# Window attention: where the band mask is added to the scores

## What was changed

The mask product goes, with its bf16 tiles; each score product starts its own part of the bank. VectorE adds the mask (f32) as it moves scores to SBUF, and takes the maximum and adds it there, in place. TensorE may write a bank again when the first of the three passes has read it.

```diff
-        ident16 = sb("ident16", [P, P], BF16)
-        mask16 = sb("mask16", [P, NK], BF16)
+        sc_read = sem("sc_read")
 ...
                 def shifted(n, odd, pair):
-                    for g in pair:
-                        v.wait_ge(sc_full[g], n + 1)
-                        nc.vector.tensor_reduce(nmax[:, g, :], PS[:, g, 0:SPAN].rearrange("p (i k) -> p i k", i=GROUP),
-                                                AX.X, ALU.max, negate=True)
-                    v.drain()
                     if not is_first(n, 2):
                         v.wait_ge(sc_turned, QUADS * (n - 1))
                     for g in pair:
+                        v.wait_ge(sc_full[g], n + 1)
                         nc.vector.tensor_tensor(sc[:, odd, g, :, :], PS[:, g, 0:SPAN].rearrange("p (i k) -> p i k", i=GROUP),
+                                                mask[:, :].unsqueeze(1).to_broadcast([P, GROUP, NK]), ALU.add
+                                                ).then_inc(sc_read, 1)
+                    v.drain()
+                    for g in pair:
+                        nc.vector.tensor_reduce(nmax[:, g, :], sc[:, odd, g, :, :], AX.X, ALU.max, negate=True)
+                    v.drain()
+                    for g in pair:
+                        nc.vector.tensor_tensor(sc[:, odd, g, :, :], sc[:, odd, g, :, :],
                                                 nmax[:, g, :].unsqueeze(2).to_broadcast([P, GROUP, NK]), ALU.add
                                                 ).then_inc(sc_ready, 1)
 ...
                 def scores(n, m, slot):
-                    for g in range(QUADS):
-                        if not is_first(n):
-                            pe.wait_ge(sc_ready, QUADS * (n - 1) + (g + 1))
-                        nc.tensor.matmul(PS[:, g, 0:SPAN].rearrange("p (i k) -> p i k", i=GROUP), ident16[:, :],
-                                         mask16[:, :].unsqueeze(1).to_broadcast([P, GROUP, NK]), start=True, stop=False)
                     for i in range(GROUP):
 ...
                         for g in range(QUADS):
+                            if i == 0 and not is_first(n):
+                                pe.wait_ge(sc_read, QUADS * (n - 1) + (g + 1))
                             quad = slice(g * QUAD, (g + 1) * QUAD)
                             done = nc.tensor.matmul(PS[:, g, i * NK:(i + 1) * NK], q[quad, slot, b0, :, :].rearrange("p e t -> p (e t)"),
-                                                    kpad[quad, slot, t:t + NK], start=False, stop=(i == GROUP - 1))
+                                                    kpad[quad, slot, t:t + NK], start=True, stop=True)
```

More of the change, by code:

```diff
@@ L829, in _ @@
                 pool.wait_ge(loaded, LOADS)
-                pool.tensor_copy(ident16[:, :], ident[:, :]).then_inc(made, 1)
-                pool.tensor_copy(mask16[:, :], mask[:, :]).then_inc(made, 1)
                 for e in range(2):
@@ L834, in _ @@
                     pool.tensor_scalar(wo[:, e, :], w[:, 3, :], par[:, 2 + e:3 + e], None, ALU.mult).then_inc(made, 1)
-                pool.wait_ge(made, 10)
+                pool.wait_ge(made, 8)
                 norm.pool(pool, 0)
@@ L842, in _ @@
                 banks.open(v)
-                v.wait_ge(made, 10)
+                v.wait_ge(made, 8)
                 norm.vector(v, 0)
@@ L932, in _ @@
             def _(act):
-                act.wait_ge(made, 10)
+                act.wait_ge(made, 8)
                 def projected(b, name, slot, it, p, last):
@@ L1026, in _ @@
                 pe.wait_ge(loaded, LOADS)
-                pe.wait_ge(made, 10)
+                pe.wait_ge(made, 8)
                 pe.wait_ge(free[0], 1)
```

## The computation

```python
HEADS, WINDOW = 8, 16
q = Wq x + bq ; k = Wk cond + bk ; v = Wv cond + bv        # pointwise over channels
k, v padded by 8 on the left and 7 on the right
dots = jnp.einsum('bhdt,bhdtw->bhtw', qh, k_win) * scale
attn = jax.nn.softmax(dots, axis=-1)
out = jnp.einsum('bhtw,bhdtw->bhdt', attn, v_win)
return Wo out + bo                                         # added to x
```

## Where the time went without the edit

| | |
|---|---|
| time, median of 3 | 4775.07 us (4765.2 to 4778.28) |
| the profiled execution: its time, its span | 4773.62 us, 4771.8 us |
| busy over the span: PE, DVE, ACT | 4384.1, 2508.8, 1804.5 us |
| window attention, 805 to 1441 us: PE, DVE, ACT busy | 564.04, 382.98, 353.12 us |
| granted TensorE clock in that stretch | 0.96 |

### Its profile

How to read it: one execution, slowest core, us unless ns; L and a number is a source line. 1 busy time by engine, 2 the same in 40 slices (tenths; PEclk the granted TensorE clock), 3 DMA queues, 4 the chain that set the end, 5 groups by cost and what they waited for, 6 DMA issues and landing times. The chain is left out here.

```text
span 4771.8 us, 59023 instructions
## 1 busy us (share of the span) xinstructions
PE 4384.1 (92%) x19986; PEld 2471.9 (52%) x19986; DVE 2508.8 (53%) x5785; ACT 1804.5 (38%) x3443; POOL 110.2 (2%) x158
## 2 busy tenths in 40 slices
PE   8999997988887999895999999999999997998898
PEld 4555554666653444363565656565656553444444
DVE  4455554666551221128948484848484805887222
ACT  2333342555550000027737363737373602332000
POOL 0000000000000000000000000000000000000111
PEclk9999998999998999997999999999999998999999
DMA  3011001111113111142343445353544443443321
GB/s 129 27 40 36 30 31 48 46 57 56 51 41 117 47 45 53 59 162 102 112 176 140 176 140 189 136 187 137 183 140 164 151 149 114 146 146 105 115 79 66
DMA packets 111786, 492.86 MB, mean 103 GB/s; under 512 B 12369, under 2 KB 14290, under 8 KB 95186
## 3 DMA queue, kind: packets, MB, share of 16 engines
q1 hardware_dynamic: 111570, 489.97, 29.1%
HBM read 414.43 MB, written 50.33 MB: 97 GB/s over the span
## 5 line engine op out<-in xcount | busy, mean ns | idle before, releaser
L1803 PE MATMUL g_ps<-g_ring,g_xT 128*128 128x344 f32 x2048 | 601.4, 454 | 66.2 <-DVE g_s L1615 66.2
L1819 PE MATMUL g_ps<-g_ring,g_sT 128*128 128x512 f32 (+1 forms) x1408 | 610.0, 593 | 0.6
L1763 PE MATMUL g_ps<-g_ring,g_xT 128*128 128x344 f32 x2048 | 597.3, 454 | 9.2 <-DMA g_ring<-in_w_gate 8.5
L1803 PEld LDWEIGHTS g_ps<-g_ring,g_xT 128*128 128x128 f32 x2048 | 387.7, 191 | 264.8 <-issue 69.2
L1763 PEld LDWEIGHTS g_ps<-g_ring,g_xT 128*128 128x128 f32 x2048 | 390.0, 191 | 217.1 <-issue 15.9
L1681 ACT ACTIVATE g_spare_act<-g_high,g_small 128x1504 bf16<-128x1504 uint16 x256 | 394.1, 1540 | 206.1 <-DVE g_small L1581 123.3
L1681 ACT ACTIVATE g_spare_act<-g_low,g_small 128x1504 bf16<-128x1504 uint16 x256 | 394.3, 1541 | 118.8 <-DVE g_small L1581 104.8
L1819 PEld LDWEIGHTS g_ps<-g_ring,g_sT 128*128 128x128 f32 (+1 forms) x1408 | 265.6, 190 | 332.2 <-issue 330.6
L1554 DVE TENSOR_SCALAR_CACHE_REDUCE g_spare<-g_low,g_small 128x1248 uint16<-128x1248 uint16 x256 | 376.9, 1510 | 17.4 <-issue 4.6
L1554 DVE TENSOR_SCALAR_CACHE_REDUCE g_spare<-g_high,g_small 128x1248 uint16<-128x1248 uint16 x256 | 376.7, 1509 | 9.1 <-issue 1.1
L593 PE MATMUL a_ps<-a_wqkv,a_xT 128*128 128x512 f32 x768 | 339.3, 595 | 0.0
(11 more groups left out here) (232 smaller groups left out, 5363.9 us busy)
## 6 DMA issues: line engine op xcount, KB each, us to landing
g_ring<-in_w_gate SPq DMA_DIRECT2D x64, 1376.0 KB, 6.1
g_ring<-in_w_up SPq DMA_DIRECT2D x64, 1376.0 KB, 5.8
g_ring<-in_w_down SPq DMA_DIRECT2D x80, 1024.0 KB, 4.8
c_vf<-c_vf SPq DMA_DIRECT2D x64, 256.0 KB, 3.8
a_xn<-in_x SPq DMA_DIRECT2D x16, 512.0 KB, 3.9
a_xr<-in_x SPq DMA_DIRECT2D x16, 512.0 KB, 3.5
x<-a_xr SPq DMA_DIRECT2D x16, 512.0 KB, 2.9
w_xn<-x SPq DMA_DIRECT2D x16, 512.0 KB, 3.9
```

Of the source, the lines that this page charges most:

```text
L1763: last = nc.tensor.matmul(PS[:, 4 + n % 4, 0:WIDE], xT[:, 2 * half + p, c, :], ring[:, b % RING, c * WIDE:(c + 1) * WIDE], start=(c == 0), ...
L1803: last = nc.tensor.matmul(PS[:, 4 + n % 4, 0:WIDE], xT[:, 2 * half + p, c, :], ring[:, b % RING, c * WIDE:(c + 1) * WIDE], start=(c == 0), ...
L1819: last = nc.tensor.matmul(PS[:, 2 * p + h, :], sT[0:q, p, c, :], ring[0:q, g % RING, col:col + BANK], start=(c == 0), stop=(c == len(IC) - 1))
```

## Timing with the edit

The edit cost 0.58% of the run time.

| | before | after |
|---|---|---|
| time, median | 4775.07 us (5 runs, 4765.2 to 4784.99) | 4800.61 us (5 runs, 4798.68 to 4805.39) |
| span of the profiled execution | 4771.8 us | 4798.8 us |
| DVE busy over the span | 2508.8 us | 2617.9 us |
| PE busy over the span | 4384.1 us | 4365.7 us |

The kernel became slower by 25.5 us, a ratio of 1.0058 with a 95% interval of 1.0039 to 1.0076. Its window attention stage ends later by about that much: the last output projection starts at 1463.67 us, where before it started at 1436.24.

A forecast was written before the change was run, and what follows sets the result against it. TensorE was taken as close to the bound in window attention, held at two places of every batch. 4775 us + 38 lost to the later copy - 21 for mask products = 4792; predicted 4791 us, range 4762 to 4812.

The forecast's parts named there:

- The gain, forecast as 21 us: Window attention, TensorE: removing four mask products a group counts for only two groups of four, 16 x 2 x 0.65 = 21 us.
- a wait for ScalarE (third group): Third group of each batch: ScalarE's chain fixes when the keys are ready, so its wait eats the 0.65 us saved.
- VectorE's copy (fourth): Fourth group: the output projection's wait for VectorE's copy of the mixed values, 1.7 us before, eats the 0.65 us saved.
- The cost, forecast as 38 us: Window attention: the third pass delays VectorE's copy that frees the output bank, 16 x (0.95 + 0.5 + 0.95) = 38 us.
- A pass is 0.88 us and 0.1 to 0.15 us of drain: VectorE's pass over a pair of score banks, three where it made two; each added pass taken as 0.95 us.
- 0.95 us in second and fourth groups: Second group's query projection has no slack behind the copy; fourth group's copy already ended a wait: 0.95 us lost in each.
- half of it in the first: First group: values wait on the same output bank, some batches with slack, so about half of 0.95 us is lost.
- VectorE's total load: VectorE over window attention: with three passes for two over each pair of score banks, its total load still fits.
- The strongest way to the other side: Window attention: bank copy less tight or SBUF passes much shorter, nearly all 41 us home, 4734 us; faster by over 0.3%: 0.15.

## Afterwards

### Why the time rose, and where the prediction was right and wrong

**The main cause.** The change gives VectorE a third pass over the scores, and VectorE runs its first pair of score banks ahead of the copy that frees TensorE's output bank. That copy comes about 0.8 us later in each group (it starts 2.72 us after the first pass instead of 1.91), and in the kernel before TensorE had little or no slack for it. With the third pass alone, all mask products kept, the kernel took 4816.1 us, 47.2 us more than the kernel before in the same series (4768.9). With the mask products alone taken away it took 4747.3 us, 21.6 us less. The difference, 25.6 us, agrees with the measured 25.5 well within the intervals. With the full change and only the copy moved ahead of the third pass, it took 4774.8 us, 5.9 us more than the kernel before instead of 25.5.

The trace has batches with nearly no slow clock in them, and these show the terms without what the clock adds. Times from the start of one output projection to the next:

| kernel | batch at full clock | mean batch |
|---|---|---|
| before | 37.42 us | 39.28 us |
| mask products taken away, two passes | 36.50 us (28.65 + 7.85, of two batches) | 37.47 us |
| third pass, mask products kept | 40.00 us | 42.00 us |
| changed | 39.18 us | 40.97 us |
| changed, copy ahead of the third pass | 36.95 us | 39.01 us |
| changed, wait filled with idle products | 39.26 us | 39.36 us |

**The gain, forecast as 21 us, was measured as 21.6, partly by luck.** The forecast took 0.65 us per group for the mask products, 41 us in all, and counted two groups of four, because a wait for ScalarE (third group) and for VectorE's copy (fourth) would take up the rest. That waits take up more than half is right: at full clock 0.92 us of a batch's 2.6 came home. The fourth group gave nothing, as forecast. But the first did not give its full 0.65 either, since its value projection now waited 0.25 us for the copy. So the step is worth 16 x 0.92 = 15 us, not 21. The rest of the 21.6 is a difference in standstills and slow clock, which the forecast did not have: they took about 1.9 us of a batch before and 1.0 us without the mask products.

**The cost, forecast as 38 us, was 41 at full clock and 47 in all.** "A pass is 0.88 us and 0.1 to 0.15 us of drain" held: the passes after take 0.87 to 0.89 us for two banks. The forecast lost 0.95 us in second and fourth groups and half of it in the first, 2.4 us a batch; the batch with the third pass alone took 2.58 us more. In the fourth group the way from the first scores to the output projection grew from 7.85 to 8.84 us, 0.99 for the forecast 0.95. In the third, the keys waited 0.8 us for the copy while the wait for ScalarE behind them fell from 15.9 to 4.5 us: as forecast, the one covers the other.

**What was mis-sized is above all the first group.** By the forecast it gains 0.15 us from both changes together (0.65 less 0.5). In the changed kernel its value projection waited 1.15 us for the copy in a batch at full clock (17.5 us in 15 over the stage), and the second group began 0.46 us later than before (13.87 us after the start of the output projection instead of 13.41). That is 0.6 us a batch, 10 us in all. At full clock the change costs 39.18 - 37.42 = 1.76 us a batch, 28 us in all, where the forecast's terms give 17.

**What the sum did not have is the clock.** It counted the longer wait ahead of the output projection and not what the wait does to TensorE. After 3.0 us of nothing to do, the granted clock was 0.56 in the next 2.6 us, so mostly at the lower of its two levels, 1.2 GHz, and the eight product records of the projection took 5.40 us instead of 3.70. The Trainium skill, "TensorE: Matmul & The Clock Gate", Part 1, says that an idle TensorE is gated to half its clock and has to be busy again for a time before it is given back; this trace agrees. With three idle products put into that wait the projection's records took 601 ns each instead of 842, and the changed kernel's ratio to the kernel before fell from 1.0058 to 1.0019, about 19 us. In the kernel before, with a wait of 1.72 us, 2 of 14 projections were slow; after, with some 3.0 us, nearly all. In between the wait alone does not decide: with about 2.1 us, 11 of 14 were slow with the copy moved, and 2 of 7 with the mask products taken away.

The clock did not push the total further from the forecast, because the kernel before lost as much in another way: in five batches TensorE stood still for 1.1 to 1.7 us within the scores of the first group, and ran at a low clock behind four of these (granted 0.73 to 0.76 from 1110 to 1123.4 us). Standstills and slow clock took 16 x 1.86 = 30 us before and 16 x 1.79 = 29 us after, estimated from the table. That the two cancel is luck, and no part of the forecast's reasons.

**VectorE's total load** was said to fit, and nearly does. It rose by 109 us (2508.8 to 2617.9), and TensorE waited 7.5 us for VectorE's handling of the queries, a wait that before wasn't there; with the copy moved ahead it was 18.4 us. This term, 0.5 us in a batch at full clock, was missing in the sum.

**The strongest way to the other side**, 4734 us with all 41 us home, did not come: with nothing added on VectorE at all, taking the mask products away gave 21.6 us.

What stays open: what makes TensorE stand still in the scores of every second batch before and not after, and whether it does so in the executions that were not profiled; and whether moved copy and filled wait together would make the change a gain, which wasn't tried. By the table, the kernel with the moved copy lies 16 x 2.06 = 33 us above its batch at full clock; that is an estimate of the most that filling could give there.

### What to carry to other kernels

Moving work from a nearly full engine to a half idle one costs by what stands behind it in the idle engine's order, not by its total: look for the one instruction there that frees a buffer, and see how close to its end the full engine starts. If such an instruction stands behind the added work, put it ahead: here that one move took back 20 of 25 us. And when a wait of TensorE grows, price the products behind it at the lower clock too, and not only at the clock of the kernel before. To see what a change is worth apart from the clock, compare single batches at full clock: a total that fits can hide two losses that cancel, as here.

### What the runs showed of the hardware

- A pass of VectorE over a bank in PSUM and one over the same data in SBUF took the same: 481 ns for the add from PSUM, 484 ns for the add and 477 ns for the maximum in SBUF, 128x316 in f32. The Trainium skill, "VectorE: DVE Perf Modes", in the section on the TRN2 errata, gives a source in PSUM a larger fixed cost than one in SBUF (120 cycles against 58, at 0.96 GHz, an estimated 65 ns less for SBUF) and beside it (N + 151) cycles for an f32 tensor_tensor. The second agrees, an estimated 486 ns for 316 elements against 484 measured; a saving by the move to SBUF isn't in this trace.
- Products whose results nobody reads made the changed kernel faster, by a ratio of 1.0019 to the kernel before instead of 1.0058: 38.4 us of them in the trace, all in a wait, and the granted clock over 555 us went to 1.00 from the changed kernel's 0.95.
